# A graph network of four layers on one core: output projections with the sums as the moving operand, and layer set-up work reordered

## The edit

In `update_block` and at the end of a layer, the product takes the weights (32 columns) as the stationary operand and the sums as the moving one, in eight pieces of 400 columns: four go to the four groups of 32 partitions of one bank, four to a second bank. VectorE then turns the result back in 32x32 blocks from PSUM into SBUF, and the additions read it there, as one instruction where there were two. In a layer, SyncE loads the first windows before the attention vectors, `w_out` and the bias; these have semaphores of their own. The lane correction of the logits is applied to the first two rounds (256 columns) ahead of the third part, and to every later round inside VectorE's loop of the third part, two rounds ahead. The clears at the end of a layer are dealt out to five engines. Stage 0 and stage 2 now share the semaphores of `gather_and_aggregate`, which are cleared between two barriers after stage 0.

```diff
+NCOLS = 16 * NT5
...
+                turned = sb(st, f"upd_turned{stage}", [P, NT5, D]) if stage >= 0 else None
...
-                        for k, (lo, hi) in enumerate(((0, 16), (16, NT5))):
-                            got = prod[0:NP5, k, 0:D * (hi - lo)].rearrange("p (t d) -> p t d", d=D)
-                            upd = x_sb[:, lo:hi, :]
-                            if stage == 0:
-                                part = tmp[:, lo:hi, :]
-                                link(dve, dve.tensor_tensor(part, got, inorm[:, lo:hi].unsqueeze(2).to_broadcast(
-                                    [NP5, hi - lo, D]), ALU.mult))
-                                link(dve, dve.tensor_tensor(part, part, b0[:, :].unsqueeze(1).to_broadcast(
-                                    [NP5, hi - lo, D]), ALU.add))
-                                link(dve, dve.tensor_tensor(upd, upd, part, ALU.add))
-                            else:
-                                link(dve, dve.tensor_tensor(upd, upd, got, ALU.add))
+                        link(dve, dve.transpose(turned[:, :, :].rearrange("p t (b q) -> p t b q", b=2),
+                                                prod[:, :, 0:NCOLS].rearrange("p b (q t) -> p t b q", t=NT5)))
+                        got = turned[0:NP5, :, :]
+                        if stage == 0:
+                            link(dve, dve.tensor_tensor(got, got, inorm[:, :].unsqueeze(2).to_broadcast([NP5, NT5, D]),
+                                                        ALU.mult))
+                            link(dve, dve.tensor_tensor(got, got, b0[:, :].unsqueeze(1).to_broadcast([NP5, NT5, D]),
+                                                        ALU.add))
+                        link(dve, dve.tensor_tensor(x_sb[:, :, :], x_sb[:, :, :], got, ALU.add))
...
-                        for t in range(NT5):
-                            got = prod[0:NP5, t // 16, D * (t % 16):D * (t % 16) + D]
-                            cols = slice(t, t + NT5 * (NP5 - 1) + 1, NT5)
-                            if stage == 0:
-                                pe.matmul(got, sums[:, 0, cols], w0[:, :], start=True, stop=False)
-                                last = pe.matmul(got, sums[:, 1, cols], w0[:, :], start=False, stop=True)
-                            else:
-                                pe.matmul(got, sums[:, 0, cols], ident[0:D, 0:D], start=True, stop=False)
-                                last = pe.matmul(got, sums[:, 1, cols], ident[0:D, 0:D], start=False, stop=True)
+                        by = w0[:, :] if stage == 0 else ident[0:D, 0:D]
+                        for b in range(2):
+                            for v in range(2):
+                                for u in range(STRIPS):
+                                    last = pe.matmul(prod[D * u:D * u + D, b, 0:NCOLS], by,
+                                                     sums[:, v, NCOLS * (2 * u + b):NCOLS * (2 * u + b) + NCOLS],
+                                                     start=(v == 0), stop=(v == 1))
                         last.then_inc(products, 1)
...
+            if stage == 0:
+                nc.all_engine_barrier()
+                for one in (idx_ready, lanes_ready, found_ready, masked_ready, folded_ready, turned_ready,
+                            rows_ready, rows_out, hot_ready, part_ready, part_added, *g_src_loaded):
+                    nc.sync.sem_clear(one)
+                nc.all_engine_barrier()
             update_block(stage)
...
-                    for h in range(HEADS):
-                        sp.dma_start(w_out[D * (h % 4):D * (h % 4) + D, h // 4, :], wl[:, D * h:D * h + D]
-                                     ).then_inc(s["weights"], 16)
-                    sp.dma_start(bgb[:, :, :], a["bgb"][one, :, :].to_broadcast([NP5, 3, D])
-                                 ).then_inc(s["weights"], 16)
-                    sp.wait_ge(s["att_zeroed"], 1)
-                    for h in range(HEADS):
-                        col = 32 - HEADS + h
-                        sp.dma_start(att_z[D * (h % 4):D * (h % 4) + D, h // 4, col:col + 1],
-                                     a["att"][one, h, :].rearrange("o c -> c o")).then_inc(s["weights"], 16)

                     def windows(j, h):
...
-                    for h in range(2):
-                        windows(0, h)
+                    windows(0, 0)
+                    sp.wait_ge(s["att_zeroed"], 1)
+                    for h in range(HEADS):
+                        col = 32 - HEADS + h
+                        sp.dma_start(att_z[D * (h % 4):D * (h % 4) + D, h // 4, col:col + 1],
+                                     a["att"][one, h, :].rearrange("o c -> c o")).then_inc(s["att_loaded"], 16)
+                    windows(0, 1)
+                    for h in range(HEADS):
+                        sp.dma_start(w_out[D * (h % 4):D * (h % 4) + D, h // 4, :], wl[:, D * h:D * h + D]
+                                     ).then_inc(s["out_loaded"], 16)
+                    sp.dma_start(bgb[:, :, :], a["bgb"][one, :, :].to_broadcast([NP5, 3, D])
+                                 ).then_inc(s["out_loaded"], 16)
                     with sp.Fori(0, TPC - 1) as j:
...
-                    pe.wait_ge(s["weights"], 16 * (4 + 2 * HEADS + 1))
+                    pe.wait_ge(s["weights"], 16 * 4)
...
                     turn(0, 1)
+                    pe.wait_ge(s["att_loaded"], 16 * HEADS)
                     score(0, 0)
...
                         for k in range(2):
-                            step(dve, dve.scalar_tensor_tensor(logits[:, :], head_is[k][:, :], gap[:, k:k + 1], logits[:, :],
-                                                               ALU.mult, ALU.add))
+                            step(dve, dve.scalar_tensor_tensor(logits[:, 0:2 * P], head_is[k][:, 0:2 * P], gap[:, k:k + 1],
+                                                               logits[:, 0:2 * P], ALU.mult, ALU.add))
+                        dve.sem_inc(s["lowered"], 4)

...
                             act.wait_ge(s["al_turned"], j + 1)
+                            act.wait_ge(s["lowered"], 2 * j + (QUARTERS + 3))
                             act.activation(staged[:, :], logits[:, bass.ds(j * P, P)], ACT.Exp
                                            ).then_inc(s["al_staged"], 1)
...
-                        def round_(j, more):
+                        def join(j, k):
+                            cols = bass.ds(j * P, P)
+                            dve.wait_ge(s["lowered"], 2 * j + (QUARTERS + 1 + k))
+                            dve.scalar_tensor_tensor(logits[:, cols], head_is[k][:, cols], gap[:, k:k + 1], logits[:, cols],
+                                                     ALU.mult, ALU.add).then_inc(s["lowered"], 1)
+
+                        def round_(j, more, joins=False):

                             for t in range(CHUNKS):
                                 h, u = divmod(t, HALF)
                                 if u == 0:
                                     bases = window_starts(dve, base_i, j, h)
+                                if joins and t in (1, 5):
+                                    join(j + 2, t // 4)
...
-                        for t in range(NT5):
-                            got = prod[0:NP5, t // 16, D * (t % 16):D * (t % 16) + D]
-                            cols = slice(t, t + NT5 * (NP5 - 1) + 1, NT5)
-                            for v in range(2):
-                                for k in range(2):
-                                    last = pe.matmul(got, sums3[:, v, k, cols], w_out[:, k, :], start=(v == 0 and k == 0),
-                                                     stop=(v == 1 and k == 1))
+                        pe.wait_ge(s["out_loaded"], 16 * (HEADS + 1))
+                        for b in range(2):
+                            for v, k in itertools.product(range(2), range(2)):
+                                for u in range(STRIPS):
+                                    last = pe.matmul(prod[D * u:D * u + D, b, 0:NCOLS], w_out[:, k, :],
+                                                     sums3[:, v, k, NCOLS * (2 * u + b):NCOLS * (2 * u + b) + NCOLS],
+                                                     start=(v == 0 and k == 0), stop=(v == 1 and k == 1))
                         last.then_inc(s["products"], 1)
...
+                        dve.wait_ge(s["out_loaded"], 16 * (HEADS + 1))
                         dve.wait_ge(s["products"], 1)
-                        for k, (lo, hi) in enumerate(((0, 16), (16, NT5))):
-                            got = prod[0:NP5, k, 0:D * (hi - lo)].rearrange("p (t d) -> p t d", d=D)
-                            bias = bgb[:, 0, :].unsqueeze(1).to_broadcast([NP5, hi - lo, D])
-                            step(dve, dve.scalar_tensor_tensor(y[:, lo:hi, :], got, 1.0 / HEADS, bias,
-                                                               ALU.mult, ALU.add))
```

(40 more changed lines are left out.)

## What the kernel has to compute

```python
h = relu(layernorm(x)); x = x + (segment_sum((h * out_norm)[src], dst) * in_norm) @ W + b     # stage 0
h = relu(layernorm(x)); x = x + segment_sum((edge_attr_16 @ kernel + bias) * h[dst], src)     # stage 1
h = relu(layernorm(x)); x = x + segment_sum(h[src], dst)                                      # stage 2
h = relu(layernorm(x)); y = h
for l in (1, 2, 3):                       # three attention layers, 8 heads of 32 channels
    xl, xr = y @ Wl[l], y @ Wr[l]
    logits = einsum('ehc,hc->eh', leaky_relu(xl[src] + xr[dst], 0.2), att[l])
    alpha = segment_softmax(logits, dst)
    out = segment_sum(alpha[:, :, None] * xl[src], dst).mean(axis=1) + b[l]
    y = batchnorm(leaky_relu(out, 0.01 or 1) + y) * g[l] + be[l]
return x + y
```

## Baseline

| what | value |
|---|---|
| time, median of 3 runs | 10390.65 us (10385.63 to 10395.07) |
| the profiled execution's time and span | 10403.44 us, 10401.6 us |
| busy, share of the span | PE 73%, DVE 64%, ACT 27%, POOL 67% |
| mean granted TensorE clock | 0.777 |
| one layer's product with `w_out`, wait of DVE for it | 47.14 us (141.4 us in three layers) |
| DVE's wait for the products of stage 0; of stages 1 and 2 together | 23.8 us; 47.7 us |
| first layer: first gather issued, alpha part begins, product with `w_out` begins | 5158.63, 6315.61, 6829.92 us |
| from a layer's store of the table (6890.24 us) to the next layer's first instruction | 10.21 us |

### Its profile

The page is one execution under the profiler, slowest core; times in us unless marked ns, Lnnn a source line. Parts: engine busy times, 40 slices in busy tenths (PEclk is TensorE's granted clock), DMA queues, the critical chain, the costliest instruction groups (busy, mean ns, idle before and its releaser), DMA issues. The chain is left out here.

```text
span 10401.6 us, 219166 instructions
## 1 busy us (share of the span) xinstructions
PE 7562.5 (73%) x59621; PEld 5576.5 (54%) x59621; DVE 6687.9 (64%) x15137; ACT 2779.6 (27%) x9073; POOL 6975.4 (67%) x7472
## 2 busy tenths in 40 slices
PE   6888887998999956899555556865553885555487
PEld 6888874665333334666433335753332774333377
DVE  8999986776999967677433338833335882333686
ACT  0122210102666610000022223422222441222242
POOL 1777775775666610577477777957775995777596
PEclk9555558998656568899777778977776996777798
DMA  1111112112333310111133330013332002333100
GB/s 11 11 12 12 11 11 60 28 28 43 77 76 77 77 61 0 24 29 28 40 89 88 89 81 19 26 50 88 88 86 57 26 25 66 90 88 88 38 26 21
DMA packets 892213, 506.08 MB, mean 49 GB/s; under 512 B 601959, under 2 KB 837537, under 8 KB 891136
## 3 DMA queue, kind: packets, MB, share of 16 engines
q1 hardware_dynamic: 714658, 421.91, 14.9%
q0 software_dynamic: 170336, 83.53, 6.0%
q10 hardware_dynamic: 7166, 0.08, 0.2%
HBM read 437.13 MB, written 66.85 MB: 48 GB/s over the span
## 5 line engine op out<-in xcount | busy, mean ns | idle before, releaser
L1500 POOL DMA_INDIRECT xs<-node_table,idx x2448 | 2376.3, 971 | 1076.7 <-issue 777.7
L1162 POOL DMA_INDIRECT xs<-node_table,idx x1224 | 1237.3, 1011 | 1022.4 <-ACT idx L1172 616.7
L1562 DVE SCALAR_TENSOR_TENSOR act_z<-z,act_z 128x1024 f32<-128x1024 f32 x612 | 721.0, 1220 | 1738.8 <-ACT act_z L1528 1738.8
L1607 PE MATMUL xt<-ident,xs 128*32 128x128 f32 x4896 | 539.2, 390 | 1556.8 <-DMA xs<-node_table,idx 1349.0
L1793 POOL TENSOR_TENSOR peak<-alpha,xs_again 128x256 f32<-128x256 f32 x2142 | 1520.9, 745 | 221.5 <-ACT alpha L1814 215.1
L1858 PE MATMUL acc<-peak 128*128 128x128 f32 x9792 | 1314.1, 287 | 219.9 <-DVE sums L1880 186.9
L1607 PEld LDWEIGHTS xt<-ident,xs 128*32 128x32 f32 x4896 | 418.5, 155 | 1803.3 <-issue 1602.1
L1858 PEld LDWEIGHTS acc<-peak 128*128 128x128 f32 x9792 | 1198.6, 192 | 331.2 <-DVE sums L1880 297.4
L530 POOL DMA_INDIRECT records_by_destination<-recd_in,row_in x800 | 975.7, 1220 | 346.0 <-issue 228.9
L977 POOL DMA_INDIRECT messages_by_source<-m_msgs,m_rows x816 | 795.6, 975 | 426.5 <-issue 246.4
L1880 DVE TENSOR_TENSOR sums<-sums,acc 128x256 f32 x2448 | 880.1, 414 | 251.6 <-PE acc L1858 248.7
(11 more groups left out here) (267 smaller groups left out, 13046.9 us busy)
## 6 DMA issues: line engine op xcount, KB each, us to landing
locb<-loc_rows SPq DMA_DIRECT2D x306, 512.0 KB
xs<-node_table,idx POOLq DMA_INDIRECT x3672
m_locb<-loc_rows SPq DMA_DIRECT2D x102, 512.0 KB
xwin<-node_table SPq DMA_DIRECT2D x2448, 16.0 KB
gathered<-xs SPq DMA_DIRECT2D x306, 128.0 KB
xs_again<-gathered SPq DMA_DIRECT2D x306, 128.0 KB, 2.1
srcb<-src_rows SPq DMA_DIRECT2D x408, 64.0 KB, 2.8
c_sent_in<-messages_by_source SPq DMA_DIRECT2D x4, 3366.0 KB, 22.1
```

What stands on the lines that cost most here:

```text
L1162: pool.indirect_dma_start(out=xs[:, h, D * u:D * u + D], out_offset=None, in_=htab, in_offset=bass.IndirectOffsetOnAxis(ap=idx[:, h, u:u + ...
L1500: pool.indirect_dma_start(out=xs[:, h, D * u:D * u + D], out_offset=None, in_=htab, in_offset=bass.IndirectOffsetOnAxis(ap=idx[:, h, u:u + ...
L1562: last = dve.scalar_tensor_tensor(act_z[:, k, :, :], z[:, k, :, :], 0.2, act_z[:, k, :, :], ALU.mult, ALU.add)
L1607: pe.matmul(xt[2 * D * q:2 * D * q + D, h, cols], xs[:, h, D * v:D * v + D], ident[:, :], start=True, stop=True)
```

## Timing with the edit

The edit saved 1.2% of the run time.

The changed kernel takes 10265.6 us (10257.62 to 10273.9, 4 runs) against 10390.93 us: 125.3 us less, a ratio of 0.988 with an interval of 0.9865 to 0.9895. I had forecast 10192 us (10155 to 10235), that is 199 us less. The direction was right; 74 us of the forecast gain did not come.

What follows compares the result with a forecast made beforehand. Serial stretches count in full, and inside loops the slowest engine counts. The terms 112 + 54 + 40 - 12 + 8 - 3 = 199 us saved gave 10192 us, range 10155 to 10235.

Steps and rivals of the forecast that it cites:

- The layer's products save 112 us: Product with w_out ending each layer: 46.77 us becomes 8 plus 1 us for VectorE's turning, about 37 us a layer less.
- The three products of stages 0 to 2 save 54 us: Products with K of 32, 24 us each: half as many passes plus the turn leave about 6 us each.
- The lane correction ahead of the loop shrinks by 40 us: Serial correction before the third part: 14.07 us falls to about 0.7 for 256 of 6528 columns, 13.3 us a layer saved.
- In the loop it costs 4 us a layer, since VectorE has room: Corrections in the third part's loop, some 0.3 us twice a round: VectorE (404.88 of 480 us) has room; 12 us charged.
- Load order: nothing: Start of a layer: first product about 7 us earlier, but GpSimd's gathers pace that part, so no gain counted.
- Clears: 8 us gained; clears after stage 0: 3 lost: Dealt-out clears save perhaps 2.5 of 10.21 us between layers; added clears and barriers after stage 0 cost about 3 us.
- a loop held up by the two corrections, at 1.5 us a round: Slower case, third part's loop: 49 rounds, three layers, 220 us, then about 10400 us; slower by over 0.2%: chance 0.01.

## Looking back

### Why the prediction was right in direction and wrong in size

The main cause of the 125 us is the layer's product. With the weights held and the sums streamed, 64 passes of 400 columns on four groups of the array took 5.58 us in place of 200 passes in 46.77 us, and the stretch from the product to the store of the table 20.1 us in place of 60.3. With that product alone put back the kernel took 10389.86 us, 124.3 us more than changed and the same as before the change. All other parts together came to nothing that these runs tell from zero (with the product put back, the ratio to the kernel before had an interval of 0.9987 to 1.0006, that is -14 to +6 us), since one of them lost 91.

- *The layer's products save 112 us.* Right; measured 3 x 40.2 = 121 us. I allowed 8 us, half-way to a halved clock; the clock was granted in full (1.00) all through the new product, so the 5.5 us stated for the full clock was the right figure. It was partly luck: sixteen slots at the 0.4 us a slot that I had read come to 6.4 us, not 5.5, and nothing in the working said which clock would be granted.
- *The three products of stages 0 to 2 save 54 us.* Right. From the product's start to the first reduction of the normalisation the trace shows 27.2, 24.7 and 24.7 us before and 9.7, 5.0 and 5.4 us after, 56 us in all.
- *The lane correction ahead of the loop shrinks by 40 us.* Right; the part fell by 13.0 us a layer, 39 in all.
- *In the loop it costs 4 us a layer, since VectorE has room.* This step failed, as a cost and as a reason: the third part grew by 30.2 us a layer, 91 in all, where I charged 12. That is 79 us, more than the whole miss of 74. With the correction put back ahead of the loop alone, the part took 514.2 us again, as before the change, and the kernel 10217.85 us, 48 us less than changed. What was meant as a gain of 28 us was a loss of 48.
- *Load order: nothing.* GpSimd's stall stayed (5.36 us before, 4.24 after), and in seven executions with the new order the first layer's first part took 1070.5 to 1084.2 us, around the 1078.3 of before. In the second and third layers all fourteen values, 1070.4 to 1081.8 us, lie under the 1083.2 of the one profiled execution before, which was itself 13 us over its median. So a gain of a few us is possible; no run isolates it.
- *Clears: 8 us gained; clears after stage 0: 3 lost.* The gap between layers fell by 2.5 us, as estimated, the last one by 2.2; the stretch from the end of stage 0's last addition to its product grew from 0.3 to 2.1 us.

Put together with the measured terms: 121 + 56 + 39 - 91 + 7 - 2 = 130 us, beside the 125 of the medians.

Why did "VectorE has room" fail? I read 404.88 us busy of 480 as 1.5 us of free time a round. VectorE's own queue shows what fills it, in the kernel before: its register loads in the 11 us from 6600 on, a little over a round (count and ns), then lines of VectorE's timeline in the same round:

```profile
L676 DVEq TENSOR_LOAD <-base_i x3: 595/598/600, 6600.6 to 6610.6; - x3
...
6601.47 1.08 DVE L1880 TENSOR_TENSOR sums<-sums,acc 128x256 f32 x3 [0.97 <-PE acc L1858]
...
6605.17 0.42 DVE L1880 TENSOR_TENSOR sums<-sums,acc 128x256 f32 x1
6606.17 1.08 DVE L1880 TENSOR_TENSOR sums<-sums,acc 128x256 f32 x3 [0.57 <-PE acc L1858]
```

Twice a round VectorE's sequencer, which reads the program and hands the engine its instructions, loads eight window starts from `base_i` into registers, 0.6 us in which it hands over nothing new; once a round the loop's branch stands there too. The idle times of 0.97 and 0.57 us a round end 0.3 us behind these loads; the profile names "PE acc" for them, the event that came last by the semaphores. The Trainium skill's page "DMA: Bandwidth & Descriptors", section "Latency and other measured facts", has about 600 ns as the floor of such a load; the trace agrees, 595 to 600 ns. With the same corrections moved to stand directly behind those loads, the idle times stayed ahead of them, 0.48 and 0.94 us long, and the third part took 541.9 us in place of 544.7 in the first layer: behind the loads there was no gap to fill. Corrections ahead of the loads were not tried. The addition of 6605.17 runs until 6605.59, beside the load that starts at 6605.3, so an instruction handed over just before a load may use time that one behind it cannot.

Nor was a correction as short as I took it: 565 ns by its record against my 0.3 us, and 0.44 and 0.53 us of VectorE's stream. With 2 of 128 columns it still lasted 430 ns, and the third part still grew by 16 us: so about half of the loss is a cost of each instruction, paid 98 times a layer where the old form had two instructions.

How the delay reached the time was told apart by letting VectorE add 96 of the 128 node columns of each part, about 1.0 us a round less (16 additions of 349 in place of 412 ns). With the corrections the third part then fell from 544.7 to 527.5 us; without them it went from 514.2 to 517.3 us, no gain. So before the change VectorE and GpSimd both filled the round of 10.0 us. Some 20 of the 30 us go when VectorE is relieved. What they were is for the most part GpSimd's idle time: additions come late, TensorE frees the source rows late, and GpSimd waits for the reload (0.44 us idle a round in the changed kernel, 0.04 before; 0.19 with the shorter additions). GpSimd's busy time also fell, from 10.20 to 10.08 us a round. The other 10 us, 0.2 us a round, stay with VectorE relieved. One stretch of the kernel with the corrections behind the register loads points at the contention told below: for 28 rounds in a row it ran at 10.2 us a round with GpSimd busy nearly without a break, at 10.16 us for its 14 multiplications where it takes 9.96 without corrections in the loop. No run settles it for the changed kernel as it stands.

I had named a loop held up by the two corrections, at 1.5 us a round, as the one way to a slower end. That mechanism was at work, at 0.62 us a round: it cost 91 us, and the kernel still ended faster.

### What to carry to other kernels

Before work is moved from a serial stretch into a loop, list one round of the engine that is to take it, sequencer included: for work placed behind them, register loads and branches count as occupied though the profile shows them as idle time. Price the moved work by its number of instructions as well as by its elements: two instructions of 7 us became 98 of half a microsecond. And where a small product stands alone, hold the operand with few columns and stream the long one; 64 passes instead of 200 was worth more than everything else here.

### What the runs showed of the hardware

- A comparison on VectorE that reads two tensors in SBUF holds up GpSimd. Timeline of the kernel before, a group of three multiplications on GpSimd, the comparison on VectorE, and then a single multiplication:

```profile
6600.42 1.76 POOL L1793 TENSOR_TENSOR peak<-alpha,xs_again 128x256 f32<-128x256 f32 x3
...
6602.47 1.36 DVE L1886 TENSOR_TENSOR peak<-iota,loc_full 128x1024 f32<-128x1024 f32 x1
...
6602.71 1.59 POOL L1793 TENSOR_TENSOR peak<-alpha,xs_again 128x256 f32<-128x256 f32 x1
```

  A multiplication takes 0.61 us, and 1.59 us when it starts while the comparison (6602.47 to 6603.83) runs; the comparison itself lasts 1.36 to 1.67 us in this kernel, against 1.22 us in the changed kernel when GpSimd is idle at its start. In this third part every multiplication over 1 us overlaps a comparison, and none without one takes over 0.62 us, though VectorE's additions, which read one tensor in PSUM and one in SBUF, run beside them. So GpSimd's 99% busy was in part waiting. The Trainium skill's page "GPSIMD Engine Reference", section "Key points", has the two share their SBUF interfaces, with contention for VectorE instructions with two SBUF inputs; the trace agrees. The corrections read two SBUF tensors as well: with 128 columns GpSimd's busy time is 10.20 us a round (452.4 / 621 x 14), with 2 columns 10.01 us, with none in the loop 9.96 us.
- The old product did not depend on the granted clock. Windows of the kernel before, in the product's first microsecond and from 6833 us on (the first number in brackets is that of passes):

```profile
6829.90:6831.00 1.10, 1.08 (x5) 1.10 (x5) 0.00 (x0) 1.10 (x1) 0.00 (x0) 1.00 0.00 0
...
6833.00:6876.00 43.00, 43.00 (x186) 43.00 (x186) 0.00 (x0) 0.00 (x0) 0.00 (x0) 0.50 0.00 0
```

  The third part had run at 1.00; within the product the clock fell from 2.4 to 1.2 GHz (1.00 to 0.50), and the passes kept coming at 0.23 us from the first to the last. The layer's new product ran at 1.00 all through. The products of stages 0 and 1, in the new form, do follow the clock: 32 passes of 400 columns took 5.55 us in stage 0 at 0.50, and 2.89 us in stage 1 at 1.00.
